# Attention front: layer-norm scales and denominators spread through DRAM, x loaded ahead, and VectorE's next statistics between the third masks and the state's mask

## The edit

The inverted denominators are transposed as they are (one 128x128 transpose), copied to SBUF, written to DRAM and read back with each head's row repeated for its 8 columns. The second layer norm's scale and shift go to DRAM and come back on all partitions; GpSimd multiplies and adds them onto a copy of x2 one turn later, for a batch e = b-2, and `scale_h` reads SBUF in place of PSUM. The two transposes back are gone, except for the last batch's, which keeps the old way. ScalarE issues these four transfers a turn. `setup` is dissolved: the weights are loaded through ScalarE's queue, the constants between the first x loads, and the loads of x run several batches ahead. VectorE's turn is cut in two (`first`, `second`), and the statistics of the next batch stand between `mask_scores(b, 2)` and `mask_state(b, 2)`, where they stood at the turn's start.

```diff
-def setup(nc, sems, wsmall, consts, W, C, ...):        # block of its own
...
 @block.sync
+            AHEAD = {1: ([2], [3]), 2: ([4], [5]), 3: ([6], [7]), 4: ([8], [9]), 5: ([10], [])}
-            def steps(b, u, n, f, c_):
-                if n is not None:
-                    load(n)
+            def steps(b, u, n, f, c_, e_, turn=None):
+                if turn is None:
+                    first, between = AHEAD.get(n, ([], []))
+                else:
+                    first, between = ([], []) if u else ([turn + 11], [])
+                for m in first:
+                    load(m)
                 if f is not None:
-                    stack(f, 1 - u)
+                    stack(f, 1 - u, between)
+            load(0)
+            sp.dma_start(C[:, :], consts).then_inc(consts_in, 16)
+            load(1)
 @block.gpsimd
+            def scale_z(b):
+                pool.wait_ge(x2_copied, b + 1)
+                pool.wait_ge(sb2_in, 16 * b + 16)
+                nc.gpsimd.tensor_tensor(x2c[:, :], x2c[:, :], sb2[:, 0, :], ALU.mult).then_inc(scaled, 1)
+            def shift_z(b):
+                pool.wait_ge(scaled, b + 1)
+                nc.gpsimd.tensor_tensor(x2c[:, :], x2c[:, :], sb2[:, 1, :], ALU.add).then_inc(z_ready, 1)
...
                 if b is not None:
                     mask_last(b, 0)
+                if e_ is not None:
+                    scale_z(e_)
+                if b is not None:
                     keep_x1(b, u)
                     mask_last(b, 1)
+                if e_ is not None:
+                    shift_z(e_)
 @block.tensor
-            def turn_spread(b):      # 4 transposes of the spread denominators
+            def turn_den(b, c_):
+                pe.wait_ge(den_step, 2 * b + 2)
+                if c_ is not None:
+                    pe.wait_ge(ln2, CT * c_ + CT)
+                nc.tensor.transpose(PS[:, 7, 0:P], den[:, :, :].rearrange("p a n -> p (a n)"), ident).then_inc(denT_psum, 1)
...
                     scores(b, u, 2, f)
+                if b is not None:
+                    turn_den(b, c_)
                 if n is not None:
                     pointwise(n)
...
                     scores(b, u, 3, f)
-                if c_ is not None:
-                    turn_z(c_)
+                if e_ is not None:
+                    logits(e_, c_, b)
                 if n is not None:
                     project(n, u, "q", 0)
-                if c_ is not None:
-                    logits(c_)
+                if final(c_):
+                    turn_z(c_)
+                    logits(c_, None, None)
                 if b is not None:
                     weigh(b, u, 3)
-                    turn_spread(b)
 @block.scalar
+            act.dma_start(W[:, :], wsmall).then_inc(weights_in, 16)
...
+            def spread_scale2_out(b):
+                act.wait_ge(shift2_ready, b + 1)
+                after_previous(act, sb2_in, b, 16)
+                act.dma_start(z_dram.rearrange("s (p t) -> p s t", p=P), scale2[:, :, :]).then_inc(scale2_out, 16)
+            def spread_scale2_in(b):
+                act.wait_ge(scale2_out, 16 * b + 16)
+                after_previous(act, z_ready, b)
+                act.dma_start(sb2[:, :, :], z_dram.unsqueeze(0).to_broadcast([P, 2, SEQ])).then_inc(sb2_in, 16)
+            def copy_den(b):
+                act.wait_ge(denT_psum, b + 1)
+                after_previous(act, den_out, b, 16)
+                nc.scalar.activation(denT[:, :], PS[:, 7, 0:P], ACT.Copy).then_inc(denT_ready, 1)
+            def spread_den_out(b):
+                act.wait_ge(denT_ready, b + 1)
+                after_previous(act, rdT_in, b, 16)
+                act.dma_start(den_dram.rearrange("h t p -> (h t) p"), denT[CT * HEADS:, :]).then_inc(den_out, 16)
+            def spread_den_in(b):
+                act.wait_ge(den_out, 16 * b + 16)
+                after_previous(act, wo_psum, b)
+                src = den_dram.rearrange("h t p -> h (t p)").unsqueeze(1).to_broadcast([HEADS, HD, SEQ])
+                act.dma_start(rdT[:, :], src).then_inc(rdT_in, 16)
...
                 if n is not None:
                     copy_xnT(n)
+                if e_ is not None:
+                    scale_h(e_)
+                if c_ is not None and not final(c_):
+                    keep_x2(c_)
                 if b is not None:
-                    spread_out(b)
                     raw_scores(b, 2)
+                    copy_den(b)
+                    spread_den_out(b)
+                if c_ is not None and not final(c_):
+                    spread_scale2_out(c_)
                 if n is not None:
                     copy_x1(n, u)
-                if c_ is not None:
-                    normalise2(c_)
-                    scale_h(c_)
+                if b is not None:
+                    spread_den_in(b)
+                if c_ is not None and not final(c_):
+                    spread_scale2_in(c_)
                 if b is not None:
                     raw_scores(b, 3)
-                if c_ is not None:
-                    copy_logits(c_)
-                if b is not None:
-                    copy_rdT(b)
+                if e_ is not None:
+                    copy_logits(e_, c_)
 @block.vector
             def divide(b):
                 dve.wait_ge(am_used, 16 * b + 16)
-                dve.wait_ge(rdT_ready, b + 1)
+                dve.wait_ge(rdT_in, 16 * b + 16)
...
-            def steps(b, u, n, f, c_):
-                if n is not None:
-                    stats(n)
+            def first(b, u, n, f, c_):        # rotate ... mask_scores(b, 2)
...
+            def second(b, u, n, f, c_):
+                if b is not None:
                     mask_state(b, 2)
                 if f is not None:
                     prefix(f, 1 - u)
                 if b is not None:
                     mask_scores(b, 3)
...
+                    stats(b + 2)
+                    second(b + (-1), 1 - u, b + 1, b, b + (-2))
+                    first(b, u, b + 2, b + 1, b + (-1))
```

More of the change, by code:

```diff
@@ L88, in program @@
     gates_dram = nc.dram_tensor("gates", (MOE, TILES, P), F32, kind="Internal").ap()
+    z_dram = nc.dram_tensor("z_rows", (2, SEQ), F32, kind="Internal").ap()
+    den_dram = nc.dram_tensor("den_rows", (HEADS, CT, P), F32, kind="Internal").ap()
     mid_dram = nc.dram_tensor("mid", (NSLOT * SLOT, P), F32, kind="Internal").ap()
@@ L160, in wait_apart, with attention_front @@
     nc.vector.memset(scratch[:, 0:1], 0.0)
[L163 to L192, removed]
+def attention_front(nc, sems, X, w, c, PS, before, ones, minus_half, eps, scratch, H, LG, raw1, w1_in, w1t, wsmall, consts, W, C, x, xt, z_dram, den_dram):
     with ExitStack() as ctx:
@@ L231, in attention_front @@
         den = sb("den", [P, 2, CT * HEADS])
[L232 to L235, removed]
+        denT = sb("denT", [P, P])
+        rdT = sb("rdT", [P, SEQ])
+        attn = rdT
         centre = state[:, 0, :]
         x2T = sb("x2T", [P, SEQ])
+        th = x2T
         st2 = sb("st2", [P, CT, 6])
@@ L240, in attention_front @@
         ve2 = sb("ve2", [P, CT])
[L241 to L244, removed]
+        scale2 = sb("scale2", [P, 2, CT])
+        sb2 = sb("sb2", [P, 2, SEQ])
+        x2c = sb("x2c", [P, SEQ])
+        h = sb("h", [P, SEQ])
+        z = h[:, :].rearrange("p (c d) -> p c d", c=CT)
         minus_one = sb("minus_one", [P, CT]); negated = sb("negated", [P, CT]); negated2 = sb("negated2", [P, CT])
+        weights_in = sem("weights_in"); consts_in = sem("consts_in"); made = sem("made")
         x_in = sem("x_in"); xt_in = sem("xt_in"); zeroed = sem("zeroed"); act_const = sem("act_const")
@@ L282, in columns, with final @@
             return t[:, bass.ds(b * SEQ, SEQ)]
+        def final(c_):
+            return isinstance(c_, int) and c_ == BATCHES - 1
         def tokens(b, t):
@@ L291, in stages @@
         def stages(eng, steps):
[L295 to L299, removed]
-                for u in range(2):
[L301 to L305, removed]
+            steps(None, 0, 0, None, None, None)
+            steps(None, 1, 1, 0, None, None)
+            steps(0, 0, 2, 1, None, None)
+            steps(1, 1, 3, 2, 0, None)
+            steps(2, 0, 4, 3, 1, 0)
+            steps(3, 1, 5, 4, 2, 1)
+            with eng.Fori(0, (BATCHES - 6) // 2) as i:
+                for u in range(2):
+                    b = i * 2 + (4 + u)
+                    steps(b, u, b + 2, b + 1, b + (-1), b + (-2), i)
+            steps(BATCHES - 2, 0, None, BATCHES - 1, BATCHES - 3, BATCHES - 4)
+            steps(BATCHES - 1, 1, None, None, BATCHES - 2, BATCHES - 3)
+            steps(None, 0, None, None, BATCHES - 1, BATCHES - 2)
         @block.sync
@@ L314, in load, with stack @@
                 sp.dma_start(columns(XT, b), xt[:, bass.ds(b * SEQ, SEQ)]).then_inc(xt_in, 16)
-            def stack(b, u):
+            def stack(b, u, between):
```

(125 more changed lines are left out.)

35 lines of the change are left out of this document (18 added, 17 removed).

## The program it belongs to

```
xn    = layernorm(x)
y     = 3-tap causal depthwise conv of xn (w_dw), then @ w_pw.T
x1    = xn + y
q,k,v = split(x1 @ w_qkv.T), 16 heads of 8
q, k  = rope(q), rope(k)
q_phi, k_phi = elu(q)+1, elu(k)+1
num   = q_phi . cumsum(k_phi (x) v)         # causal linear attention
denom = sum(q_phi * cumsum(k_phi))          # one value per head and token
attn  = (num / (denom + 1e-6)) @ w_o.T
gate  = sigmoid((x1 - shift(x1)) @ w_gate.T + b_gate)
x2    = x1 + gate * attn
h     = (x2 - mu) / sqrt(var + 1e-5) * ln_g + ln_b
gate logits = h @ w_moe_gate.T              # then 4 experts on h, then three more stages
```

## Baseline

| | |
|---|---|
| median of 3 runs | 1444.76 us (1444.63 to 1665.04) |
| profiled execution, its own time | 1442.64 us |
| its span | 1440.8 us |
| PE busy | 1246.4 us (87%) |
| DVE busy | 994.5 us (69%) |
| ACT busy | 851.2 us (59%) |
| POOL busy | 747.4 us (52%) |
| granted PE clock, mean | 0.93 |
| DVE, mask of scores (L772), 192 of them | 119.6 us busy, 678 ns each, 27.1 us idle before them |
| POOL, mask of scores (L360), 64 of them | 81.5 us busy, 1274 ns each |

### One profiled run, no edit

One profiled execution on the slowest core, in us unless ns is written; L12 is line 12 of the kernel. 1 busy time (PEld: TensorE's weight loads), 2 busy tenths in 40 slices (PEclk: granted clock), 3 DMA queues, 4 the chain that ended last, 5 costly groups with the idle time before them and its releaser, 6 DMA issues. The chain is left out here.

```text
span 1440.8 us, 33135 instructions
## 1 busy us (share of the span) xinstructions
PE 1246.4 (87%) x10102; PEld 973.0 (68%) x10102; DVE 994.5 (69%) x3311; ACT 851.2 (59%) x1768; POOL 747.4 (52%) x939
## 2 busy tenths in 40 slices
PE   3799999999986899999999991886499999649998
PEld 1566767676664677777777771776277777539997
DVE  4588888888853689999999986677377777422221
ACT  2365656565534788888888880555266667525554
POOL 3365656565530144454545454333657887526666
PEclk9899999999975999999999995999699999869999
DMA  2111111111011312113121222665311112178872
GB/s 77 57 36 56 34 54 34 54 35 53 21 40 33 88 32 59 51 44 66 44 66 39 61 49 74 192 200 169 96 36 53 61 57 53 57 257 301 262 265 65
DMA packets 73147, 121.71 MB, mean 84 GB/s; under 512 B 10002, under 2 KB 36891, under 8 KB 73072
## 3 DMA queue, kind: packets, MB, share of 16 engines
q1 hardware_dynamic: 61040, 97.68, 22.5%
q0 software_dynamic: 9856, 21.52, 4.8%
q10 hardware_dynamic: 2176, 1.61, 0.4%
HBM read 83.54 MB, written 29.88 MB: 79 GB/s over the span
## 5 line engine op out<-in xcount | busy, mean ns | idle before, releaser
L1176 DVE TENSOR_TENSOR m_Sl<-m_S,m_Sh 128x512 fp32r<-128x512 f32 x256 | 206.2, 816 | 38.6 <-ACT m_S L1098 37.0
L1093 ACT ACTIVATE m_Sh<-PS,W 128x512 fp32r<-128x512 f32 x256 | 177.3, 692 | 60.8 <-PE PS L1016 43.2
L1098 ACT ACTIVATE m_S<-PS,W 128x512 f32<-128x512 f32 x256 | 175.6, 686 | 8.2 <-DVE m_Sl L1176 8.2
L1476 POOL DMA_INDIRECT rows<-r_row,r_posi x128 | 136.2, 1064 | 34.8 <-issue 34.5
L772 DVE TENSOR_TENSOR am<-PS,C 128x512 f32<-128x512 f32 x192 | 119.6, 678 | 27.1 <-PE PS L466 26.7
L1719 PEld LDWEIGHTS PS<-f_wt,f_hid 128*128 128x128 f32 x960 | 119.9, 192 | 4.3
L1014 PE MATMUL PS<-m_HH,m_w1h 128*128 128x512 f32 x256 | 107.5, 420 | 17.2 <-ACT m_S L1098 11.1
L1719 PE MATMUL PS<-f_wt,f_hid 128*128 128x128 f32 x960 | 120.2, 275 | 0.0
L1708 PE MATMUL PS<-f_xT,f_wt 128*128 128x256 f32 x480 | 120.1, 387 | 0.0
L360 POOL TENSOR_TENSOR am<-am,C 128x512 f32<-128x512 f32 x64 | 81.5, 1274 | 52.4 <-ACT am L648 50.9
L1031 PE MATMUL PS<-m_Sl,m_w2h 128*128 128x512 f32 x256 | 102.9, 402 | 1.3 <-DVE m_Sl L1176 0.7
(11 more groups left out here) (244 smaller groups left out, 3070.8 us busy)
## 6 DMA issues: line engine op xcount, KB each, us to landing
f_wt<-wr SPq DMA_DIRECT2D x40, 578.0 KB, 4.1
f_row<-rows SPq DMA_DIRECT2D x40, 260.0 KB, 2.8
f_wt<-wr SPq DMA_DIRECT2D x40, 256.0 KB, 2.8
m_gb<-gates SPq DMA_DIRECT2D x8, 1024.0 KB, 7.8
m_raw<-gates SPq DMA_DIRECT2D x8, 1024.0 KB, 7.9
f_row<-rows SPq DMA_DIRECT2D x40, 132.0 KB, 2.1
mid<-f_res SPq DMA_DIRECT2D x20, 256.0 KB, 3.3
H<-x SPq DMA_DIRECT2D x16, 256.0 KB, 2.9
```

The costliest lines, as they stand in the source:

```text
L1093: nc.scalar.activation(Sh[:, n % 4, :], PS[:, n % 3, :], ACT.Silu, bias=w("b1")[:, n:n + 1]).then_inc(sh_ready, 1)
L1098: nc.scalar.activation(S[:, n % 3, :], PS[:, n % 3, :], ACT.Silu, bias=w("b1")[:, n:n + 1]).then_inc(s_ready, 1)
L1176: nc.vector.tensor_tensor(Sl[:, n % 4, :], S[:, n % 3, :], Sh[:, n % 4, :].bitcast(F32), ALU.subtract).then_inc(sl_ready, 1)
L1476: nc.gpsimd.indirect_dma_start(out=self.rows, out_offset=bass.IndirectOffsetOnAxis(ap=self.posi[:, u, t:t + 1], axis=0), in_=self.row[:, u ...
```

## A guess before measuring

VectorE was taken as nearest to a limit in the front's steady turns. Net 1.5 us over 14 full turns (21 us) and 8 us at the start gave 1444.8 - 21 - 8 = 1416 us, range 1402 to 1436.

## On the chip

The edit saved 2.6% of the run time.

The changed kernel takes 1406.54 us (median of 10 runs, 1397.73 to 1413.57) against 1445.58 us for the kernel before on the same chips: a ratio of 0.9742, with a 95% interval of 0.9714 to 0.9770. It is 2.6% faster, 39 us by the medians. The ratio leaves out one execution of the kernel before, at 1665.04 us, which lies far above its other nine. The profiled executions differ by 31.6 us (1442.64 to 1411.08 us); that of after is 4.5 us slower than its median. What follows explains these 31.6 us.

A forecast was written before the change was run, and what follows sets the result against it.

The forecast's parts named there:

- The limit: Front's steady turns: VectorE is nearest to a limit, busy 85.84 us of 100; overlapping matmuls and waits inflate TensorE's 97.20.
- The gaps were added up: VectorE's idle waits in a front turn, 1.1 + 0.2 + 0.5, are freed: 1.8 us a turn, net 1.5 us.
- the first gap: VectorE's idle 1.1 us a turn before the state product, to be filled with the 1.3 us of statistics.
- side gain: Front turn: TensorE loses two sets of four transposes, ScalarE some 2.7 us of copies; neither should become the limit.
- The charge for GpSimd: Two more GpSimd products in each front turn count against the gain: 0.3 us a turn charged.
- The start: Kernel start: with constants, barrier and statistics overlapped, the first pointwise product begins near 11, not 18.93: 8 us gained.
- The way it might have been slower: ScalarE, awaiting two DRAM round trips before the fourth scores' copy, held 2.4 us beyond slack: 38 us lost over 16 turns.

## Afterwards

### Why the prediction was right

**Main cause.** A turn of the front lost 1.45 us on the mean (24.25 to 22.79 between divisions), 21.8 us over 15 spacings, because two things were done together: the next batch's statistics (1.3 us of VectorE) went into the gap before the state's product, and the chain that set the time of the division (layer norm scaled by ScalarE, logits, last weighing, denominators' transpose and copy) was cut by the ways through DRAM. Neither pays by itself as it does with the other. The move without the ways through DRAM gave 24.31 us a turn, no gain; the ways without the move 23.65, a gain of 0.6. Part of the mean lies at the front's two ends: in the ten middle turns it is 1.25 us (23.90 to 22.66), and at a granted clock of 1.00 it is 1.04 (23.43 to 22.39), of which the move alone gives nothing (23.42). The other 9.3 us came before the first division, at 63.9 in place of 73.2 us.

**The time.** Predicted were 1416 us, 1402 to 1436, and a gain of 29 us; measured 1406.54 us, and the profiled executions differ by 31.6. The medians differ by 39. The runs of after spread over 16 us and follow the granted clock (mean 0.946 in the run of 1397.7 us, 0.926 in that of 1413.6), and what of the last 7 us is the kernel and what is the clock stays open.

**The limit.** It was argued that VectorE was nearest to a limit, and TensorE's 97% no sign of one. That held. In the ten middle turns VectorE is busy 204.2 us before and 207.0 after, 20.4 and 20.7 us a turn, while the turn shrinks from 23.90 to 22.66. The whole gain is idle time taken out. TensorE's lost transposes are not the cause by themselves: with the same TensorE work but the move taken out, it is busy 231.4 us in its ten middle turns, against 223.0 with the move and 232.4 before, so its busy time follows the length of the turn. The turn itself was taken as 24.4 us from a count of 12 divisions in 293 us, where 24.25 is right; this did no harm.

**The gaps were added up, and that was the weak step.** The sum took 1.1 us for the state product's gap, 0.2 for x and 0.5 for the denominators' copy as if each came free by itself. The size was right on the mean (1.8 less 0.3, against 1.45 measured, though 1.25 in the middle turns), the reason was not complete. With the move and early x but the old ways, the first gap was filled as foreseen and reopened at once in front of the division: its wait for the copied denominators was 36.8 us over 16 turns, against 19.7 before, and 1.65 to 1.82 us in each of its middle turns. The prediction saw a wait of 0.5 us a turn there and took it for the whole of what the old way cost; in truth it was what was left of it while the statistics hid the rest. That the first gap would pay its full length by itself is the step that failed; the sum came true because the change held both halves, and that was luck. With the move taken out of the changed kernel alone, the kernel took 1429.1 us, so 1.3% hang on the move; with the move alone on the old kernel, 1437.7 us.

**Which way counts.** The prediction booked the two ways through DRAM as a side gain ("TensorE loses two sets of four transposes"). Two runs sort them: with only the denominators sent the old way 1415.3 us and 22.88 us a turn, with only the layer norm's scales sent the old way 1419.9 us and 23.09 us a turn. With the move, the layer norm's way is enough for most of the gain of a turn (22.72 us in the ten middle turns, against 22.66 with both ways and 23.90 before). The denominators' alone gives less than its mean shows, for all its middle turns (22.93 us) ran at a granted clock of 1.00, where the whole change takes 22.39 and the kernel before 23.43; that kernel also holds two steps of TensorE until the denominators are copied, which may make its share look too small. Each helps without the other because both cut the same chain.

**The charge for GpSimd.** 0.3 us a turn was set aside for VectorE being slowed beside two more GpSimd products. One operation paid: the addition of x1 to x2, both operands in SBUF, went from 692 to 1050 ns, and back to 692 when the products were taken out. The first phi stayed about where it was (974, then 995 ns). So 0.36 us, for another operation than the one it was read from; what of it lengthens a turn no run shows. The Trainium skill, in *SBUF — State Buffer*, section "SBUF: two separate sides", says that VectorE with two SBUF inputs and a GpSimd operation that reads SBUF exclude each other for a whole instruction; these durations agree in which operation is hit, but not in how. By the same section of the Trainium skill the one that starts first keeps the port and the other is blocked. Here GpSimd's product started first (in one turn at 317.21 us, the addition at 318.43), and both got longer, the product to 1.72 us where GpSimd's addition behind it took 1.27.

**The start.** 8 us were predicted from the first pointwise product starting near 11 in place of 18.93; it started at 14.97, 4.0 us earlier. The constants landed only for an operation at 8.78, and the tap products behind them still took 3.75 us beside GpSimd's memset (0.48 us ahead of it, in the run with setup as a block of its own). But 9.3 us had been won by the first division. A part not foreseen is the early x: in the old order the third batch's statistics idled 11.22 us for it until 46.30, in the new they run at 29.47. Early x with the move, on the old kernel, brought the first division from 73.2 to 68.1 us. Setup as a block of its own, put back into the changed kernel, cost 6.5 us there and 0.6% of the time (1416.4 us). The two, 5.1 and 6.5 us, are more than the 9.3 us together, so they overlap, and how they share it was not measured. A right total hid one part that was too large and one that was missing.

**The way it might have been slower.** ScalarE was feared to be held by the DRAM round trips before it copies the fourth scores. It is held: in a middle turn it idles 2.67 us, which the profile puts down to the scales' way out, and copies 1.2 us after the scores are done (307.18, copy at 308.36). But in the old order the layer norm's work kept it 2.0 us behind the same scores (307.27, copy at 309.24). The new wait is shorter than the chain that it replaced.

### What to carry to other kernels

A gap before one wait is worth its length only if the next wait behind it does not move up in its place. Before adding gaps up, fill the first one on paper and follow each later operation of the engine to what releases it: a wait of half a microsecond there may be the tip of a wait of almost two, hidden by the very work that is to be moved. If it is, move the work and cut the chain together, and don't expect either to be worth the same alone.

Compare the turns of two kernels at the same granted clock. Here that changed a reading: two variants 0.2 us a turn apart by their means (22.88 and 23.09) are 0.65 apart at a clock of 1.00.

In a pipelined loop, look for loads issued one turn ahead in the first turns, too: here one of them idled VectorE for 11.22 us, where the steady turns showed 0.2 us each.

### What the runs showed of the hardware

- A transfer of 4 KB from SBUF to DRAM (the scales, 15 of them) took 3.2 us from issue to landing in the median, one of 32 KB 3.1 us, and reading back 256 KB 4.2 us and 512 KB 5.2 us. A round trip of 4 KB of data with its broadcast back thus takes more than 8 us by the sum of the two; its result was not needed until a turn later.
- The first two tap products of 128x128 on VectorE took 3.80 us before and 3.75 us after, while GpSimd filled a 128x4096 tile; the third, after it, took 0.34 and 0.33 us. Ahead of the memset, with setup as a block of its own, the first two took 0.48 us.
- The old front had turns of 24.4 and 23.4 us in alternation, at a mean granted clock of 0.93 and 1.00: in the longer ones TensorE was granted the lower level (0.50, 1.2 GHz) for some 3 us. With the statistics at the turn's start all ten middle turns had 0.93 (23.8 us), with only the layer norm's way undone all had 1.00 (22.9 us).
